# Output projection as three passes over split operands, and the scores' maximum in two operations

## The edit

The projection's two operands are split into high and low parts and multiplied in three passes. `wo` shares one buffer with `wq`, so its load waits for `centred`; ScalarE makes its high half and GpSimd its low half at the start of pass 1. The attended rows are staged in `x_t`, and their transpose in `h_hi` and `h_lo`. The transpose moves ahead of the gate logits and of the probabilities' transposes; ScalarE's third weight copy of a pass moves behind the probabilities' copies. The scores' banks are ordered so that each half of the scores lies in two adjacent banks, and VectorE takes the maximum of each half by itself. The host no longer permutes the columns of `w_q` and `w_k`. New semaphores (`wo_high`, `wo_low`, `s_first`, `at_low`) are declared, and `mean_of` moves into `hid`.

```diff
@@ -173,10 +173,11 @@
     early += 2 * BATCH * KEYS
     assert early <= ROW_BUFS * ROW
 
-    wq_c, wo = (sb(n, KT * DIM) for n in ("wq_c", "wo"))
-
-    attn_both = sb("attn_both", 2 * DIM)
-    wq, attn, attn_t = attn_both[:, :], attn_both[:, 0:DIM], attn_both[:, DIM:2 * DIM]
+    wq_c = sb("wq_c", KT * DIM)
+    wo_hi, wo_lo = sb("wo_hi", KT * DIM, F32R), sb("wo_lo", KT * DIM, F32R)
+
+    w_in_full = sb("w_in_full", KT * DIM)
+    wq = wo = w_in_full[:, :]
     gate = sb("gate", KT * EXPERTS)
     bias_b = sb("bias_b", EXPERTS)
     w_stage = sb("w_stage", STAGES * PART)
...
@@ -213,7 +213,8 @@
     v_rows0 = sb("v_rows0", CHUNKS * HD)
     probs, probs_t = sb("probs", PCOLS), sb("probs_t", PCOLS)
 
-    th, score, ranked, top8 = (sb(n, 4 * EXPERTS) for n in ("th", "score", "ranked", "top8"))
+
+    th, score, ranked, top8 = (v_rows0[:, cols(n, 4 * EXPERTS)] for n in range(4))
     top8_i = sb("top8_i", 4 * EXPERTS, U32)
     onehot, picked, picked_r = (sb(n, 4 * TOPK * EXPERTS) for n in ("onehot", "picked", "picked_r"))
     chosen, ranks2, dest_f = (sb(n, 4 * TOPK) for n in ("chosen", "ranks2", "dest_f"))
...
@@ -240,6 +241,8 @@
     act_s, hid = sb("act_s", DIM), sb("hid", 2 * DIM)
     h_hi, h_lo = sb("h_hi", DIM, F32R), sb("h_lo", DIM, F32R)
     v_raw = hid[0:KEYS, 0:BATCH * DIM]
+
+    mean_of = hid[:, 0:P]
     v_rows = v_rows0[:, :], act_s[:, 0:CHUNKS * HD]
     is_mine, shares = sb("is_mine", TOPK), sb("shares", TOPK)
     share, place = sb("share", TILES_B), sb("place", TILES_B, I32)
...
@@ -302,7 +305,8 @@
                 sp.dma_start(to[0:CHUNK_REST, WHOLE_CHUNKS, :],
                              value_rows[b, WHOLE_CHUNKS * P:, :]).then_inc(s[f"v_in{b}"], 16)
             sp.dma_start(turned[:, 3:9, :], xt_tiles[:, 3:9, :]).then_inc(s["xt2_in"], 16)
-            sp.dma_start(wo[:, :], wot).then_inc(s["wo_in"], 16)
+            sp.wait_ge(s["centred"], 1)
+            sp.dma_start(wo, wot).then_inc(s["wo_in"], 16)
             sp.dma_start(resid_tiles[:, 3:9, :], x_tiles[:, 3:9, :]).then_inc(s["x2_in"], 16)
             for n, part in enumerate(PART_ORDER):
                 if n == STAGES:
...
@@ -416,6 +420,11 @@
 
             query_scale(0)
             for i in range(TILES):
+                if i == 1:
+                    pool.wait_ge(s["wo_high"], 1)
+                    for kt in range(KT):
+                        pool.tensor_tensor(wo_lo[:, cols(kt)], wo[:, cols(kt)], wo_hi[:, cols(kt)].bitcast(F32),
+                                           ALU.subtract).then_inc(s["wo_low"], 1)
                 for t in SCATTERS.get(i, ()):
                     scatter(t)
                 parts = parts_at(i)
...
@@ -458,7 +467,7 @@
         @block.scalar
         def _(act):
             act.dma_start(ctx_t, ctxt).then_inc(s["ctx_in"], 16)
-            act.dma_start(wq[:, :], wqt).then_inc(s["wq_in"], 16)
+            act.dma_start(wq, wqt).then_inc(s["wq_in"], 16)
             act.dma_start(wv, wvt).then_inc(s["wv_in"], 16)
             act.dma_start(gate[:, :], gatet).then_inc(s["gate_in"], 16)
             act.dma_start(bias_b[:, :], bias.partition_broadcast(P)).then_inc(s["bias_in"], 16)
...
@@ -558,6 +567,9 @@
             act.dma_start(value_rows.rearrange("b (h k) d -> k b h d", k=KEYS),
                           v_raw.rearrange("k (b h d) -> k b h d", b=BATCH, d=HD)).then_inc(s["v_stored"], 16)
             for i in range(TILES):
+                if i == 1:
+                    act.wait_ge(s["wo_in"], 16)
+                    act.activation(wo_hi[:, :], wo, ACT.Copy).then_inc(s["wo_high"], 1)
                 if live(i - 3):
                     normed_rows(i - 3)
                 if live(i - 4):
...
@@ -566,18 +578,18 @@
                 for t in SHARED_SPLIT.get(i, ()):
                     shared_high(t)
                 peaks(i)
-                high_parts(parts_at(i)[2:])
                 exponentials(i, 0)
                 exponentials(i, 1)
                 if live(i + 1):
                     copied(q_hi[:, :], q_b[:, 0:DIM], "q_ps", i + 2, "q_high")
+                if live(i - 1):
+                    copied(h_hi[:, :], a_b[:, 0:DIM], "at_ps", i, "at_out")
                 if live(i - 4):
                     logits(i - 4)
-                if live(i - 1):
-                    copied(attn_t[:, :], a_b[:, 0:DIM], "at_ps", i, "at_out")
                 probs_out(i, 0)
                 probs_out(i, 1)
                 probs_out(i, 2)
+                high_parts(parts_at(i)[2:])
 
             tokens_t(TILES - 4)
             normed_rows(TILES - 3)
...
@@ -587,7 +599,7 @@
             tokens_t(TILES - 3)
             silu(0)
             normed_rows(TILES - 2)
-            copied(attn_t[:, :], a_b[:, 0:DIM], "at_ps", TILES, "at_out")
+            copied(h_hi[:, :], a_b[:, 0:DIM], "at_ps", TILES, "at_out")
             logits(TILES - 3)
             tokens_t(TILES - 2)
             silu(1)
...
@@ -663,8 +675,12 @@
                 dve.wait_ge(s["pv_ps"], t + 1)
                 dve.reciprocal(row_inv[:, :].unsqueeze(2), heads[:, :, HD:HV]).then_inc(s["inv_done"], 1)
                 dve.wait_ge(s["inv_done"], t + 1)
-                tt(v3(attn[:, :], HEADS), heads[:, :, 0:HD],
+                tt(v3(x_t[:, cols(t)], HEADS), heads[:, :, 0:HD],
                    row_inv[:, :].unsqueeze(2).to_broadcast([P, HEADS, HD]), ALU.mult).then_inc(s["normed"], 1)
+
+            def attended_low(t):
+                dve.wait_ge(s["at_out"], t + 1)
+                tt(h_lo[:, :], a_b[:, 0:DIM], h_hi[:, :].bitcast(F32), ALU.subtract).then_inc(s["at_low"], 1)
 
             def query_low(t):
                 dve.wait_ge(s["q_high"], t + 1)
...
@@ -788,11 +804,14 @@
             stats_variance(0)
 
             for i in range(TILES):
-                dve.wait_ge(s["s_ps"], i + 1)
                 if i == 0:
                     dve.wait_ge(s["filled"], 16)
-                dve.tensor_reduce(v3(row_max[:, :], 4)[:, :, 0:HEADS_PER_BANK], score_view,
-                                  axis=AXX, op=ALU.max).then_inc(s["maxed"], 1)
+
+                for half in range(2):
+                    dve.wait_ge(s["s_ps" if half else "s_first"], i + 1)
+                    dve.tensor_reduce(v3(row_max[:, :], 4)[:, 2 * half:2 * half + 2, 0:HEADS_PER_BANK],
+                                      score_view[:, 2 * half:2 * half + 2],
+                                      axis=AXX, op=ALU.max).then_inc(s["maxed"], 1)
                 if live(i - 2):
                     residual(i - 2)
                     residual_mean(i - 2)
...
@@ -809,6 +828,9 @@
                     route_masks(g)
                 if live(i + 1):
                     query_low(i + 1)
+                if live(i - 1):
+                    attended_low(i - 1)
+                if live(i + 1):
                     stats_mean(i + 1)
                     stats_variance(i + 1)
                 if i == 0:
...
@@ -895,6 +917,7 @@
             divided(TILES - 1)
             ranks_picked(before)
             placed(before)
+            attended_low(TILES - 1)
             shared_low(4)
             shared_low(5)
             hidden(0)
...
@@ -1015,16 +1038,16 @@
                     pe.wait_ge(s["k_masked"], 4 * (batch + 1))
                 for half in range(2):
 
-                    need(pe, s["pt_out"], 3 * t + half - 1)
+                    need(pe, s["pt_out"], 3 * t - 2 * (1 - half))
                     for r in range(2):
                         band = slice(64 * r, 64 * r + 64)
                         q = [v[band, cols(half, P)] for v in (q_hi, q_lo)]
                         k = [v[band, cols(batch * 2 + half, BANK_COLS)] for v in (k_hi, k_lo)]
-                        last = product(bank[2 * r + half][:, 0:BANK_COLS], q, k, group=False)
-                last.then_inc(s["s_ps"], 1)
+                        last = product(bank[2 * half + r][:, 0:BANK_COLS], q, k, group=False)
+                    last.then_inc(s["s_ps" if half else "s_first"], 1)
 
             def peaks(t):
-                pe.wait_ge(s["maxed"], t + 1)
+                pe.wait_ge(s["maxed"], 2 * (t + 1))
                 pe.transpose(q_b[:, PEAK_COL:PEAK_COL + P], row_max[:, :], ident[:, :]).then_inc(s["peak_ps"], 1)
 
             def shifted(t):
...
@@ -1059,15 +1082,15 @@
             def attn_transposed(t):
                 pe.wait_ge(s["normed"], t + 1)
                 need(pe, s["x1_done"], t)
-                transposed(a_b, attn).then_inc(s["at_ps"], 1)
+                transposed(a_b, x_t[:, cols(t)]).then_inc(s["at_ps"], 1)
 
             def projected(t):
                 if t == 0:
-                    pe.wait_ge(s["wo_in"], 16)
-                pe.wait_ge(s["at_out"], t + 1)
+                    pe.wait_ge(s["wo_low"], KT)
+                pe.wait_ge(s["at_low"], t + 1)
                 for kt in range(KT):
-                    last = mm(a_b[:, 0:DIM], attn_t[:, cols(kt, P)], wo[:, cols(kt)],
-                              start=kt == 0, stop=kt == KT - 1)
```

(21 more changed lines are left out.)

## The program it belongs to

```python
# x: 2 x 1024 x 256, ctx: 2 x 77 x 256, 16 heads of 16
q = layernorm(x) @ w_q.T          # heads: 16 x 16
k, v = ctx @ w_k.T, ctx @ w_v.T
attn = softmax(q k^T / 4)         # over 77 keys, per head
x = x + (attn v) @ w_o.T          # <- the output projection
# then x + FFN(layernorm(x)): 8 routed experts, the top 2 per token, and a shared one
```

## Where the time went without the edit

| | |
|---|---|
| median of the runs | 302.75 us |
| the profiled execution, own time | 303.46 us |
| its span in the profile | 301.7 us |
| mean granted TensorE clock | 0.981 |
| TensorE matmul busy | 281.9 us, 93% |
| VectorE / ScalarE / GpSimd busy | 184.0 / 166.2 / 141.2 us |
| projection (L1069), share of the chain that ended last | 5% |
| `wo` transfer, share of that chain | 2% |
| one maximum (L794), x16 | 1.44 us |
| one 256-column copy by ScalarE (L468) | 0.38 us |
| one 512-column copy by ScalarE (L493) at 30.20 us | 0.62 us |
| one 256-column subtraction by VectorE (L847) | 0.42 us |
| one 256-column subtraction by GpSimd (L414) | 0.73 us |

### Its profile

How to read it: one execution, slowest core, us unless ns; L and a number is a source line. 1 busy time by engine, 2 the same in 40 slices (tenths; PEclk the granted TensorE clock), 3 DMA queues, 4 the chain that set the end, 5 groups by cost and what they waited for, 6 DMA issues and landing times.

```text
span 301.7 us, 6574 instructions
## 1 busy us (share of the span) xinstructions
PE 281.9 (93%) x1995; PEld 247.3 (82%) x1995; DVE 184.0 (61%) x700; ACT 166.2 (55%) x405; POOL 141.2 (47%) x232
## 2 busy tenths in 40 slices
PE   8689999999999999889978799999999999999975
PEld 7478889988888878869756688888889889888863
DVE  0747555556665667655756476666666666663554
ACT  2146887777777655446422245665665555554421
POOL 8002976666668742574665003333333333334270
PEclk9999999999999999987997999999999999999999
DMA  6259733343331010211237223333333333311597
GB/s 232 21 136 390 231 105 106 104 106 105 99 112 39 36 56 1 73 71 37 74 107 195 73 73 91 107 108 97 117 104 104 102 106 105 107 53 53 210 388 256
DMA packets 27357, 35.37 MB, mean 117 GB/s; under 512 B 8156, under 2 KB 18652, under 8 KB 27324
## 3 DMA queue, kind: packets, MB, share of 16 engines
q1 hardware_dynamic: 20288, 24.30, 26.5%
q0 software_dynamic: 3408, 9.41, 8.9%
q10 hardware_dynamic: 3627, 1.25, 1.7%
HBM read 22.07 MB, written 12.87 MB: 116 GB/s over the span
## 4 chain that ended last, share of the span: by engine, by line
PE 77%; DMA 10%; DVE 3%; issue 2%; SPq 2%; ACT 2%; another core or an unknown queue 2%; POOL 1%; POOLq 0%
PE psum L983 12%; PE psum L985 11%; PE psum L984 11%; PE psum L1053 10%; PE psum L989 8%; PE psum L1042 5%; PE psum L1069 5%; PE psum L1007 4%; DMA w_hi<-results 3%; DMA wo<-in_wo 2%; PE psum L1036 2%; DMA value_rows<-hid 1%; PE psum L1087 1%; DMA lists<-rows,dest 1%
## 5 line engine op out<-in xcount | busy, mean ns | idle before, releaser
L445 POOL DMA_INDIRECT results<-probs_t,place x39 | 37.3, 956 | 76.8 <-ACT probs_t L552 76.8
L1053 PEld LDWEIGHTS psum<-vals,probs_t 128*128 128x128 f32 x320 | 38.3, 194 | 3.5 <-issue 2.6
L414 POOL TENSOR_TENSOR w_lo<-w_stage,w_hi 128x256 fp32r<-128x256 f32 x54 | 37.8, 731 | 6.7 <-ACT w_hi L493 6.7
L1053 PE MATMUL psum<-vals,probs_t 128*128 128x51 f32 x320 | 40.0, 274 | 0.4 <-DVE vals L620 0.4
L794 DVE TENSOR_REDUCE row_max<-psum 128x16 f32<-128x1232 f32 x16 | 23.1, 1441 | 25.9 <-PE psum L985 25.9
L405 POOL DMA_INDIRECT lists<-rows,dest x32 | 31.6, 987 | 14.5 <-issue 7.9
L847 DVE TENSOR_TENSOR h_lo<-psum,h_hi 128x256 fp32r<-128x256 f32 x55 | 23.3, 423 | 21.3 <-ACT h_hi L468 21.0
L537 ACT ACTIVATE act_s<-psum,share 128x256 f32<-128x256 f32 x39 | 18.5, 475 | 31.9 <-issue 25.0
L983 PE MATMUL psum<-w_lo,h_hi 128*128 (+1 forms) x110 | 31.6, 287 | 4.7 <-DVE h_lo L847 4.7
L983 PE MATMUL psum<-w_lo,x_hi 128*128 (+1 forms) x82 | 35.7, 436 | 0.0
L985 PE MATMUL psum<-w_hi,x_hi 128*128 (+1 forms) x82 | 32.4, 395 | 0.0
(11 more groups left out here) (169 smaller groups left out, 678.4 us busy)
## 6 DMA issues: line engine op xcount, KB each, us to landing
w_stage<-in_ffn SPq DMA_DIRECT2D x27, 256.0 KB, 2.8
probs<-lists SPq DMA_DIRECT2D x39, 131.0 KB
w_hi<-results SPq DMA_DIRECT2D x6, 512.0 KB, 6.2
out_x<-resid SPq DMA_DIRECT2D x6, 256.0 KB, 2.9
lists<-pad_rows SPq DMA_DIRECT2D x9, 131.0 KB
w_hi<-results SPq DMA_DIRECT2D x4, 256.0 KB, 9.9
x_t<-in_xt SPq DMA_DIRECT2D x1, 896.0 KB, 9.2
resid<-in_x SPq DMA_DIRECT2D x1, 896.0 KB, 11.1
```

The lines of the kernel that those rows point to most:

```text
L414: pool.tensor_tensor(w_lo[:, to], w_stage[:, of], w_hi[:, to].bitcast(F32), ALU.subtract).then_inc(s["split_lo"], 1)
L445: pool.indirect_dma_start(results, bass.IndirectOffsetOnAxis(ap=place[:, j:j + 1], axis=0), y_rows[:, cols(par)], None).then_inc(b_out[par ...
L1053: last = mm(o_b[:, head_base(c) * HV:(head_base(c) + VHEADS) * HV], probs_t[:, cols(c, P)], vals[:, cols(batch * CHUNKS + c, VHEADS * HV)] ...
```

## Timing with the edit

Run time went up by 3.6%.

The changed kernel takes 313.62 us in the median (310.95 to 315.11, 9 runs) against 302.7 us before: a ratio of 1.0356, 95% interval 1.0322 to 1.0389, or 10.9 us slower. That lies outside the forecast range, on the forecast side.

The account below looks back on a forecast made before the run. The prediction took TensorE's own instruction order as the path in the attention loop. Its terms summed as 302.75 - 2.8 + 3.5 + 1.2 + 1.1 = 305.75 us, given as 305.8 us, range 302.6 to 309.0.

Parts of the forecast that it names:

- The wait for `wo`, +3.5 us for tile 1: Tile 1: ScalarE waits for `wo` before reading the peaks, so tile 2's scores start near 30.3 instead of 26.82 us.
- VectorE has idle time: Attention loop: the attended rows' low part is ready before its use, as their transpose moves up; no cost was added.
- The clock, +1.2 us as half of 2.5 us: Behind about 4 us of TensorE idling: a lower granted clock would cost about 2.5 us, of which half is taken.
- The gain, -2.8 us as 0.2 us for each of 14 tiles: Output projection, once per tile: six split passes replace four full-precision records, saving 0.2 us in each of 14 undisturbed tiles.
- Tile 15 and behind the loop, +1.1 us: There the transpose precedes work that covered its wait, and the low part adds a VectorE step to an exposed wait.
- The maximum in halves buys nothing: Scores' maximum: it ends about half a microsecond sooner, but TensorE is still in the weighted sums, so no gain.
- The way to the other side, 301.4 us with 0.3 us a tile: Whole kernel: clock holds, tail waits are absorbed, 16 tiles give back 4.8 us against 3.5; chance of faster 0.15.

## Review

### Why the forecast of 305.8 us was wrong

The measured time is 313.6 us, 10.9 above the time before, where 3.0 had been forecast. The side and the first cause were right; the sum missed by 7.9 us.

The main cause: the first use of `wo` moved from the end of tile 1's work to its start. ScalarE waits for it before it reads the peaks, and TensorE has nothing to do for 3 us, and again in tile 2 (0.75 us, or 2.3 us with its clock held up), as VectorE's late set-up (keys and values of the second batch) then ends behind the scores. Tiles 0 to 3 take 29.4 us instead of 22.7, 6.7 of the 9.8 us between the profiles. The wait put alone into the kernel before costs 4.7 us (302.4 to 307.0). With the load moved ahead, so that the wait is gone, and TensorE's gaps filled with unused products, the changed kernel takes 307.6 us against 311.4 with the same kind of fills and the wait. So the wait is worth some 4 to 5 of the 10.9 us.

A second part of the loss isn't the wait's: from tile 12 to the first routed rows the changed kernel takes 5.6 us more than before (3.6 with the gaps of both filled), and the kernel with the wait alone takes no more than before there. By stages of the profiles, in the forecast's terms: tiles 0 to 3 were to cost 4.7 us with the clock and cost 6.7; the gain was to be 2.8 and is 0.9 in tiles 3 to 12; the end was to cost 1.1 and cost 5.6 from tile 12 on. The start and the late stage together came out 1.6 us shorter, which no run ties to the change. The steps that failed are therefore three terms: what follows tile 1 in the set-up tiles and the work around four scatters stood in the sum with nothing, and the gain was sized too high.

- *The wait for `wo`, +3.5 us for tile 1.* The right mechanism; alone it is 4.7 us with the low clock behind it. The load landed sooner than forecast (the high half was started at 23.5 us, not 25.7; tile 0's maxima were 1.7 us earlier too), so the gap was 3.0 us and not 4. What failed is what the forecast took for granted behind it, that "VectorE has idle time". The low part itself was ready in time in tile 1 (28.1 us, the projection at 28.6), but in tile 2 VectorE had no slack. It runs the low part, four key products and four value steps before the next maximum, and the value steps, 0.97 us before, took 2.0 us beside GpSimd's weight subtraction and 3.1 us in a run where the two met in full. From the scores of tile 2 to tile 3's maxima are 12.5 us instead of 10.1, which the wait alone does not make (10.1). This term of 2.4 us, with the lower clock in it, was missing.
- *The clock, +1.2 us as half of 2.5 us.* The gaps did bring the clock down, from a mean of 0.981 to 0.956. With every gap filled by idle products the changed kernel gained 2.2 us (1.2 by the ratios), and the kernel before, filled likewise, 2.7 us, and the two were then still 11.8 us apart. So it is a loss that both have, and as a term of the difference it is about zero over the whole kernel, give or take 3 or 4 us (an estimate from the intervals of the two ratios). Within the profiles it did shift: tiles 12 to 15 lost 3.8 us as they ran and 1.4 us with the clock held. In "TensorE: Matmul & The Clock Gate", Part 1, the Trainium skill says that "the default state is throttled, and activity releases the throttle". By that rule, most of the traces agree: the lower level (1.2 of 2.4 GHz) follows gaps, and stays away through the loop where all gaps were filled. One does not: with `wo` loaded early and the gaps filled it was 0.50 from 24 to 26 us, with no gap above 0.37 us in the 12 us before.
- *The gain, -2.8 us as 0.2 us for each of 14 tiles.* It was 0.15 us a tile (7.61 us instead of 7.76), 0.9 us over tiles 3 to 12. From the projection's start to the next scores are 0.89 us instead of 0.96: the six passes in the later stage (0.71 us) had no switch from another kind of matmul in front of them. The other 0.08 us lie between the maxima and the projection (3.84 us instead of 3.92). And it was not banked to the end: in tile 12 TensorE only came sooner to a stop that ends 5.8 us behind the first of four scatters in both kernels.
- *Tile 15 and behind the loop, +1.1 us.* The right mechanism: from tile 15's maxima to the first routed rows it was 1.8 us as the kernels ran and 2.2 us with the clock held. With the attended rows' transpose first, TensorE stood 2.8 us in tile 15. With the old order put back that gap was 1.0 us and the stretch 37.9 us instead of 41.6, but the kernel as a whole took 318.8 us, as the projection then waited in every steady tile (7.93 us each) and tiles 0 to 3 took 32.9 us.
- *The maximum in halves buys nothing.* It was not run alone. In the steady tiles TensorE is still in its weighted sums when the maxima are done, as forecast, and where VectorE was late the two halves (2 x 0.79 us) are no shorter than the one operation (1.44 us).
- *The way to the other side, 301.4 us with 0.3 us a tile,* needed twice the gain per tile that was measured.

What stays open: the 2.0 us by which the changed kernel exceeds the kernel with the wait alone in tiles 0 to 3, which the profiles place behind tile 2's scores but no run took away by itself; how the 3.6 us from tile 12 on, with the gaps filled, split between the order, the low part and the scatters; and why VectorE and ScalarE are released late beside four scatters. Single executions of one kernel lie some 4 us apart here, and the clock's dips fall in other places from kernel to kernel, so terms under 1 us are read from profiles and not shown by times.

### What to carry to other kernels

When a matmul's operand gets a preparation on other engines, cost the place where those engines wait in their own order, not only the transfer: an in-order engine that waits for a late operand holds back everything that the main engine needs of it. Price the gain at the spot, with the matmuls that stand in front of it there. After a shift by a few microseconds, look for pairs of engines that now run side by side and did not before, above all in the set-up tiles. A loss to the clock should be judged against the same loss in the kernel before, with its gaps filled too. And put a suspected cost alone into the kernel before: the stages that then stay as they were show what else the change has cost.

### What the runs showed of the hardware

- VectorE products of two SBUF operands took 0.80 us for three, and 1.32, 1.78 and 2.39 us where GpSimd subtracted at the same time, while its two maxima over PSUM took 1.49 us beside such subtractions (at 31.70 us in the changed kernel) and 1.50 us without (at 18.74). The Trainium skill, "SBUF — State Buffer", section "SBUF: two separate sides", has VectorE instructions with two SBUF inputs and GpSimd instructions that read SBUF take turns at a shared pair of ports; the traces agree.
- A gap of 1.06 us on TensorE in tile 12, in a stretch that was otherwise busy, was followed by the lower clock, and one of 0.59 us in the same place was not. Once the clock fell to 0.50 without a gap above 0.37 us in the 12 us before.
- In a kernel with four scatters in a row, ScalarE and VectorE started what waits for TensorE as late as 5.8 us behind the first of them (tile 12 before and after, and tile 15: 135.05 - 129.22 and 142.93 - 137.13), though TensorE's records of that work had ended. With the gaps filled the same step in tile 12 came 5.8 us behind the first scatter again (107.55 - 101.73).
- A low clock can swallow what a shorter wait gives: with `wo` early, its gaps not filled, TensorE's longest wait in tile 1 fell from 2.98 to 1.92 us, and 16 records of one loop took 3.65 us instead of 1.99.
